# Merging the head of a causal attention into the pipeline before it, and moving its masks off TensorE

## The edit

`step_d(0)` now runs between `step_ab(16)` and `step_ab(17)` on TensorE, ScalarE, VectorE and GpSimd, with the statistics of the first tiles moved to match. S1's mask is written into PSUM by ScalarE (`h_seed`) behind the exponentials of the tile before; the first tile's is still made by matmuls. S2 is computed without a mask, and GpSimd sets the masked part of the exponentials to zero with two `affine_select` (`h_sel`), for which PV waits. TensorE's order at the head of a step becomes value product, PV, S1. The rows of the experts' down weights are split in 2 chunks of 128 and 4 of 112 instead of 5 of 128 and 1 of 64, and ScalarE copies the four, VectorE the two. The GpSimd semaphores `n0_ep` to `n3_ep` become one, `n_ep`, and `step_d` loses an argument.

```diff
@@ -24,8 +24,8 @@
 E = 8
 I = 704
 IH = I // 2
-KI = (I + P - 1) // P
-IR = I - (KI - 1) * P
+KI = 6
+KB = 112
 GU = KD * 2 * I
 WE = GU + KI * D
 NJ = B + E - 1
...
@@ -364,8 +363,8 @@
             load(gu[:, :, 0, :], rows(dr["gateT"][e], KD), "experts_in")
             load(gu[:, :, 1, :], rows(dr["upT"][e], KD), "experts_in")
             wd = W[:, e, GU:WE].rearrange("p (k d) -> p k d", k=KI)
-            load(wd[:, 0:KI - 1, :], rows(dr["downT"][e, 0:(KI - 1) * P, :], KI - 1), "experts_in")
-            load(wd[0:IR, KI - 1, :], dr["downT"][e, (KI - 1) * P:I, :], "experts_in")
+            load(wd[:, 0:2, :], rows(dr["downT"][e, 0:2 * P, :], 2), "experts_in")
+            load(wd[0:KB, 2:KI, :], rows(dr["downT"][e, 2 * P:I, :], KI - 2), "experts_in")
 
         for t in range(B):
             sp.wait_ge(s["b_nTs"], t + 1)
...
@@ -504,11 +504,11 @@
                 pool.wait_ge(s["c_y"], 4 * w + 4)
                 pool.tensor_tensor(h[:, w, :], h[:, w, :], acc[w % 2], ALU.add).then_inc(s["c_acc"], 1)
 
-        def step_d(i, pi):
-            t, w = at(i, 0), at(i, 4)
+        def step_d(i):
+            t, r, w = at(i, 0), at(i, 2), at(i, 4)
             if w is not None:
                 rstd("e1", w % 2, w, 1e-5)
-            for x in ((0, 1, 2, 3) if i == 0 else (i + 3,)):
+            for x in (2,) if i == 0 else (3, 4) if i == 1 else (i + 3,):
                 if x < B:
                     rstd("d0", x % 2, x, 1e-5)
             if t is not None:
@@ -519,11 +519,23 @@
                     rot = slice(H * x, H * (x + 1))
                     pool.tensor_tensor(pad[t % 2][:, x, :, 0:HD], rot_a[:, rot], rot_b[:, rot], ALU.add
                                        ).then_inc(s["d_qf"], 1)
+            if r is not None:
+                for f in range(2):
+                    half = EX1[:, f].rearrange("p j (g q) -> p (j g) q", g=2)
+                    pool.wait_ge(s["h_exp"], 2 * r + f + 1)
+                    pool.affine_select(out=half, in_=half, compare_op=ALU.is_ge, fill=0.0, base=0,
+                                       pattern=[[0, 8], [1, P]], channel_multiplier=-1).then_inc(s["h_sel"], 1)
 
         pool.wait_ge(s["prep"], 3)
-        for i in range(-6, B + 2):
+        for i in range(-6, B):
             step_ab(i)
-        stepped(step_d, B, 5)
+        rstd("d0", 0, 0, 1e-5)
+        rstd("d0", 1, 1, 1e-5)
+        step_ab(B)
+        step_d(0)
+        step_ab(B + 1)
+        for i in range(1, B + 4):
+            step_d(i)
 
         def index(dst, row, j, name):
             pool.tensor_copy(dst, idx_i[:, row, bass.ds(j, 1)]).then_inc(s[name], 1)
...
@@ -741,27 +753,26 @@
         pe.wait_ge(s["small_in"], 16 * 8)
         pe.wait_ge(s["wa"], 2)
         pe.wait_ge(s["wv_s"], 2)
-        for i in range(-6, B + 2):
-            step_ab(i)
 
         def xn_T(t):
 
             pe.wait_ge(s["d_xn"], t + 1)
             if due(t):
                 pe.wait_ge(s["d_vf"], t)
+            else:
+                pe.wait_ge(s["b_x3"], B)
+                pe.wait_ge(s["b_OT"], B)
             transpose(b5[:, D:2 * D], xn[t % 2], KD, "d_T")
 
-        def step_d(i, pi):
+        def step_d(i):
             t, q, r, u, w = (at(i, k) for k in range(5))
 
-            def scores(left, right, k, mask, name):
-                for j in range(4):
-                    masked(PS[:, j, :], mask)
+            def scores(left, right, k, fresh, name):
                 for g in range(4):
                     for j in range(4):
                         rows_ = slice(32 * j, 32 * j + k)
-                        ins = pe.matmul(PS[:, j, g * P:(g + 1) * P], left[rows_, g, :], right[rows_, g, :], start=False,
-                                        stop=True, skip_group_check=True)
+                        ins = pe.matmul(PS[:, j, g * P:(g + 1) * P], left[rows_, g, :], right[rows_, g, :],
+                                        start=fresh and g == 0, stop=True, skip_group_check=True)
                 ins.then_inc(s[name], 1)
 
             def heads_T(bank, src, name):
...
@@ -770,8 +781,13 @@
                                        src[:, 4 * g:4 * g + 4, :].rearrange("p h c -> p (h c)"), ident[:])
                 ins.then_inc(s[name], 1)
 
-            if u is not None:
-                pe.wait_ge(s["h_exp"], 2 * u + 2)
+            if t is not None:
+                pe.wait_ge(s["d_xT"], t + 1)
+                if due(t - 3):
+                    pe.wait_ge(s["h_upd"], t - 3)
+                product(b5[:, 0:D], kt(xT[t % 2]), kt(w_v1), "d_v")
+            if u is not None:
+                pe.wait_ge(s["h_sel"], 2 * u + 2)
                 pe.wait_ge(s["d_rot"], 3 * min(i, B))
                 for g in range(4):
                     for j in range(4):
...
@@ -779,17 +795,15 @@
                         ins = pe.matmul(b4[32 * j:32 * j + 32, g * P:(g + 1) * P], vaug[u % 4][:, 4 * g + j, :],
                                         EX1[:, g // 2, j, lo:lo + P], start=True, stop=True)
                 ins.then_inc(s["h_PV"], 1)
-            if t is not None:
-                pe.wait_ge(s["d_xT"], t + 1)
-                if due(t - 3):
-                    pe.wait_ge(s["h_upd"], t - 3)
-                product(b5[:, 0:D], kt(xT[t % 2]), kt(w_v1), "d_v")
             if r is not None:
                 pe.wait_ge(s["h_qTs"], r + 1)
                 pe.wait_ge(s["h_kTs"], r + 1)
-                if due(2 * r):
-                    pe.wait_ge(s["h_exp"], 2 * r)
-                scores(qT[r % 2], kT[r % 2], HD, mask_qk, "h_S1")
+                if due(r):
+                    pe.wait_ge(s["h_seed"], 2 * r)
+                else:
+                    for j in range(4):
+                        masked(PS[:, j, :], mask_qk)
+                scores(qT[r % 2], kT[r % 2], HD, False, "h_S1")
             if u is not None:
                 pe.wait_ge(s["h_OTs"], u + 1)
                 pe.wait_ge(s["h_qTs"], min(i - 1, B))
...
@@ -822,7 +836,7 @@
                 transpose(b6, en[w % 2], KD, "e_T")
             if r is not None:
                 pe.wait_ge(s["h_qMs"], r + 1)
-                scores(kT[r % 2], qT[r % 2], HD + 1, mask_kq, "h_S2")
+                scores(kT[r % 2], qT[r % 2], HD + 1, True, "h_S2")
             if w is not None:
                 pe.wait_ge(s["e_xT"], w + 1)
                 product(b6[:, D:D + E], kt(eT[0]), kt(w_router), "e_lg")
...
@@ -835,17 +849,25 @@
                     pe.wait_ge(s["e_lgs"], w + 1)
                 if u is not None:
                     pe.wait_ge(s["h_o"], u + 1)
+                if not due(q):
+                    pe.wait_ge(s["c_y"], 4 * B)
+                    pe.wait_ge(s["c_lb"], B)
                 heads_T(b6, pad[q % 2][:, 0], "h_QT")
                 pe.wait_ge(s["d_qf"], 2 * q + 2)
                 if r is not None:
                     pe.wait_ge(s["h_qMs"], r + 1)
                 heads_T(b7, pad[q % 2][:, 1], "h_KT")
 
-        pe.wait_ge(s["masks"], 9)
+        for i in range(-6, B + 1):
+            step_ab(i)
+        pe.wait_ge(s["masks"], 8)
         pe.wait_ge(s["ident_b"], 1)
         pe.wait_ge(s["w1_in"], 16 * 7)
         xn_T(0)
-        stepped(step_d, B, 5)
+        step_d(0)
+        step_ab(B + 1)
+        for i in range(1, B + 4):
+            step_d(i)
 
 
         pe.wait_ge(s["e_lgs"], B)
...
@@ -886,7 +908,7 @@
                 if due(j4):
                     pe.wait_ge(s["f_y"], j4)
                 for k in range(KI):
-                    r = P if k < KI - 1 else IR
+                    r = P if k < 2 else KB
                     w = W[0:r, bass.ds(e, 1), GU + k * D:GU + (k + 1) * D].rearrange("p a d -> p (a d)")
                     ins = pe.matmul(b7[:, 0:D], hT[u][0:r, k, :], w, start=k == 0, stop=k == KI - 1)
                 ins.then_inc(s["f_down"], 1)
@@ -900,13 +922,11 @@
             if j3 is not None:
                 uh = (pi - 3) % 2
                 pe.wait_ge(s["f_hm"], j3 + 1)
-                for bank, name, done in ((b5, "f_Ta", "f_hTa"), (b6, "f_Tb", "f_hTb")):
+                for bank, name, done, w, lo, n_ in ((b5, "f_Ta", "f_hTa", P, 0, 2), (b6, "f_Tb", "f_hTb", KB, 2 * P, 4)):
                     if due(j3):
                         pe.wait_ge(s[done], j3)
-                    for n in range(3):
-                        k = n if bank is b5 else n + 3
-                        w = P if k < KI - 1 else IR
-                        ins = pe.transpose(bank[0:w, n * P:(n + 1) * P], hm[uh][:, k * P:k * P + w], ident[:])
+                    for n in range(n_):
+                        ins = pe.transpose(bank[0:w, n * P:(n + 1) * P], hm[uh][:, lo + n * w:lo + (n + 1) * w], ident[:])
                     ins.then_inc(s[name], 1)
             if j2 is not None:
                 if due(j2):
...
@@ -1044,23 +1064,24 @@
             if i == 1:
                 copy(w_e[:, 1, :], w_e[:, 1, :], "wf_s", scale=col[:, 3:4])
 
-        act.wait_ge(s["w0_in"], 48)
-        for i in range(-6, B + 2):
-            step_ab(i)
 
```

(128 more changed lines are left out.)

## The program it belongs to

```python
def _L1_attn_ref(x, Wq, Wk, Wv, Wo):           # x: layer norm of h; 16 heads of 16
    q, k, v = heads(x @ Wq.T), heads(x @ Wk.T), heads(x @ Wv.T)
    q = _rope_embed(q)
    k = _rope_embed(k)
    scores = jnp.einsum('bhqd,bhkd->bhqk', q, k) / jnp.sqrt(Dh)
    causal = jnp.triu(jnp.full((S, S), neg_inf), k=1)
    attn = jax.nn.softmax(scores + causal, axis=-1)
    out = jnp.einsum('bhqk,bhkd->bhqd', attn, v)
    return out.transpose(0, 2, 1, 3).reshape(B, S, Dm) @ Wo.T

def _L1_ffn_ref(...):                           # 8 experts, width I = 704, top 1 by a router
    for e in range(E):
        g, u = xe @ gate_w[e].T, xe @ up_w[e].T
        ye = (silu(g) * u) @ down_w[e].T
        out = out + where(mask, ye, 0)
```

## Where the time went without the edit

| | |
|---|---|
| median of 3 runs | 855.71 us (855.31 to 856.59) |
| profiled execution, its own time | 854.76 us |
| its span in the profile | 853.0 us |
| PE busy | 735.5 us (86%) |
| DVE busy | 423.2 us (50%) |
| ACT busy | 239.1 us (28%) |
| POOL busy | 315.3 us (37%) |
| chain that ended last | PE 73%, DVE 7%, DMA 5% |

### Profiler output for the unedited kernel

How to read it: one execution, slowest core, us unless ns; L and a number is a source line. 1 busy time by engine, 2 the same in 40 slices (tenths; PEclk the granted TensorE clock), 3 DMA queues, 4 the chain that set the end, 5 groups by cost and what they waited for, 6 DMA issues and landing times.

```text
span 853.0 us, 16451 instructions
## 1 busy us (share of the span) xinstructions
PE 735.5 (86%) x5914; PEld 482.3 (57%) x5915; DVE 423.2 (50%) x933; ACT 239.1 (28%) x527; POOL 315.3 (37%) x563
## 2 busy tenths in 40 slices
PE   1856899998999999986899999998529999999993
PEld 1544565555655655543576667665416666666662
DVE  3755577667776565523566575655342222222221
ACT  1223434433344433331233333333201111111110
POOL 4863455555554332324222222120022343434331
PEclk9987899999999999998999999999659999999997
DMA  7400000000000000005900000000280111111110
GB/s 216 125 14 7 8 7 8 9 1 2 2 3 2 1 2 2 1 2 201 308 27 14 27 26 26 15 26 26 77 271 26 39 44 43 41 45 45 39 33 12
DMA packets 27507, 38.87 MB, mean 46 GB/s; under 512 B 5101, under 2 KB 20654, under 8 KB 27440
## 3 DMA queue, kind: packets, MB, share of 16 engines
q1 hardware_dynamic: 23360, 27.73, 10.0%
q0 software_dynamic: 4080, 10.23, 4.2%
HBM read 31.52 MB, written 7.21 MB: 45 GB/s over the span
## 4 chain that ended last, share of the span: by engine, by line
PE 73%; DVE 7%; DMA 5%; SPq 4%; issue 4%; ACT 3%; POOL 2%; DVEq 0%; POOLq 0%; ACTq 0%
PE PS L591 28%; PE PS L876 14%; PE PS L891 8%; PE PS L763 4%; PE PS L604 4%; PE PS L585 3%; DMA W<-W 3%; SPq L373 3%; PE PS L769 2%; PE PS L630 2%; PE PS L710 2%; PE PS L779 2%; PE PS L909 2%; SPq L325 2%; ACT W L930 2%
## 5 line engine op out<-in xcount | busy, mean ns | idle before, releaser
L591 PE MATMUL PS<-W 128*128 128x256 f32 (+3 forms) x968 | 309.2, 461 | 20.0 <-ACT W L930 7.5
L591 PEld LDWEIGHTS PS<-W 128*128 128x128 f32 x968 | 162.3, 198 | 108.9 <-issue 74.3
L930 ACT ACTIVATE W<-PS 128x256 f32<-128x256 f32 (+2 forms) x210 | 82.3, 408 | 241.2 <-PE PS L585 120.3
L876 PE MATMUL PS<-W,late 128*128 x368 | 121.7, 475 | 1.8 <-DVE late L1482 1.8
L876 PEld LDWEIGHTS PS<-W,late 128*128 128x128 f32 x368 | 67.9, 194 | 40.2 <-issue 11.9
L585 PE MATMUL PS<-ident,W 128*128 128x128 f32 x288 | 50.0, 288 | 22.1 <-DVE W L1144 19.3
L415 POOL TENSOR_SCALAR rs<-mv 128x1 f32<-128x1 f32 x80 | 19.7, 246 | 120.0 <-DVE mv L1136 119.2
L430 POOL TENSOR_TENSOR rs<-rs,neghalf 128x1 f32<-128x1 f32 x96 | 57.0, 594 | 8.0
L585 PEld LDWEIGHTS PS<-ident,W 128*128 128x128 f32 x288 | 33.9, 143 | 43.0 <-issue 27.6
L544 POOL DMA_INDIRECT out<-v_all,si x23 | 23.2, 1009 | 90.0 <-DVE v_all L1458 86.1
L520 POOL TENSOR_TENSOR pad<-W 128x256 f32<-128x256 f32 x32 | 22.5, 725 | 81.2 <-DVE W L1369 81.2
(11 more groups left out here) (168 smaller groups left out, 1044.4 us busy)
## 6 DMA issues: line engine op xcount, KB each, us to landing
W<-in_gateT SPq DMA_DIRECT2D x8, 704.0 KB, 9.7
W<-in_upT SPq DMA_DIRECT2D x8, 704.0 KB, 11.0
W<-in_downT SPq DMA_DIRECT2D x8, 640.0 KB, 10.4
W<-in_L_ffn_We SPq DMA_DIRECT2D x8, 256.0 KB, 6.3
xn_rows<-W SPq DMA_DIRECT2D x16, 128.0 KB, 1.7
h_rows<-h SPq DMA_DIRECT2D x16, 128.0 KB, 1.8
W<-W SPq DMA_DIRECT2D x64, 2.0 KB
W<-in_downT SPq DMA_DIRECT2D x8, 64.0 KB, 11.0
```

Source lines behind the costliest of these rows:

```text
L591: ins = pe.matmul(dst, a, b, start=n == 0, stop=n == len(lhsT) - 1)
L876: ins = pe.matmul(PS[:, 1 + 2 * half + n, 0:IH], xsT[u][:, k, :], w, start=k == 0, stop=k == KD - 1)
L930: act.activation(dst, src, ACT.Copy, **k).then_inc(s[sem], 1)
```

## Timing with the edit

Faster: a run takes 3.8% less time than it did.

The changed kernel takes 823.67 us (median of 4 runs, 820.89 to 824.50), against 856.15 us for the kernel before (4 runs): a ratio of 0.962, 95% interval 0.960 to 0.9641. The forecast was 825 us, between 817 and 835.

A forecast was written before the change was run, and what follows sets the result against it. The prediction took TensorE to set the pace in the causal attention. From 855.7 us it took 29.5 for masks, added 3.5 for new waits and took 5 for the handover: 824.7 us, predicted as 825, between 817 and 835.

The forecast's parts named there:

- the masks' matmuls: Causal attention: removing 15 S1 sets of 0.86 us and 16 S2 sets of 1.04 us from TensorE's chain saves 29.5 us.
- the new work would just fit: Causal step: seeds end 5.2 us after S2 starts, within TensorE's 5.7; the second select ends at 4.4, PV due at 4.7.
- the 2 to 3 us that were allowed: Steady causal steps: new waiting of 0.1 to 0.2 us a step, 2 to 3 us in all.
- The rival: Causal attention: selects at GpSimd's add rate take 2.9 us, the step some 13.9, the kernel about 876 us; slower 0.03.
- The term for the last causal steps: Last causal steps: 1 us more of waiting, since PV has nothing to hide behind there.
- The down chunks: nothing: Experts' down weights: the new split leaves the count of matmuls and transposes alone, so it changes nothing.
- The handover: First transpose to first S1 mask, 13.7 us: with the first causal step run inside the pipeline, some 5 us go.
- The head: The same stretch ahead of the first S1 mask, shortened by merging the first causal step into the pipeline: some 5 us less.

## Review

### Why the prediction was right in its total, and where its terms were not

**The main cause of the 32.5 us is the masks' matmuls, as forecast.** The mask matmuls were on TensorE's critical path: two sets of four in each causal step, 0.86 and 1.04 us, in a step of 12.32 us. With the masks written by ScalarE and cut by GpSimd the step is 10.47 us. With both masks put back as matmuls, and PV ahead of the value product again, the step is 12.32 us again and the kernel takes 847.6 us (843.3 to 852.3) instead of 823.7. That is 24 us by the medians, and about 20 us by the shorter runs. In the traces, the 14 steps from the first S1 to that of tile 14, the last but one, take 171.1 us with the mask matmuls, in the kernel before and with them put back, and 146.6 us without; with the tail, where the clock took some of it back, the causal attention gained 19.9 us.

**That the new work would just fit was right.** The forecast estimated a select at 1.1 us from a GpSimd copy of 1,536 elements; it takes 1.07. The seeds take 1.97 us, as the exponentials do. The selects end 3.2 us after the exponentials start; the weight loads of PV wait 0.5 us for them, and TensorE's matmuls 0.1. A step in the middle lost only 0.05 us of the 1.90 that the masks took, and the first 14 steps together 2.1 of 26.6 us, within the 2 to 3 us that were allowed. The rival, selects at the rate of GpSimd's adds and 876 us, did not come about.

**The term for the last causal steps was mis-sized.** The forecast gave them 1 us, for a PV with nothing to hide behind; with the 2 to 3 us for the steady steps that made 3.5 us of the 29.5 to be given back. It was 9.6 us (29.5 - 19.9), of which 7.5 in the last steps. The step that failed is that these steps were priced as if the clock stayed full. In the profile of the changed kernel the clock granted fell to 1.2 GHz from about 554 us, before the last two S2, instead of at the last one as in the kernel before, and an S2 took 2.02 us instead of 1.22. With 24 useless matmuls in the waits there, the clock stayed at 2.4 GHz through 570 us and the kernel took 816.5 us, 7.2 us less than the changed kernel, with the same waits for VectorE and GpSimd. The Trainium skill, in "TensorE: Matmul & The Clock Gate", under "What's actually happening", says that the clock gate is set by how busy TensorE has been recently; the run with the useless matmuls agrees, with the granted clock at 1.00 where it had been 0.72 and 0.67.

Why the clock falls just there is not shown. The missing mask matmuls are not enough to explain it: with the first causal step no longer inside the pipeline, and no masks on TensorE either, the clock held through tile 14's S2, and from tile 14's S1 to the last logits took 34.2 us, where the kernel before takes 34.3. With the masks put back, it fell early, and the same stretch took 38.3 us, where the changed kernel takes 38.9.

**"The down chunks: nothing" was wrong.** The forecast counted matmuls and transposes, which stay the same, and not the gaps between them. The old last chunk had 64 rows, and TensorE's weight loads stood still for 0.33 us before its two loads and again after them. A step of the 23 routed experts' tiles took 8.59 us with it and takes 8.21 without, which shortened that stage by 9.7 us. With the old chunks put back alone the kernel takes 832.6 us, 8.9 us more by the medians. Some 7 us of it are the chunks': in the traced run 9.8 us in the routed experts, less 3.0 in the wait for their weights. That run lost 4.0 us more ahead of the last logits, where the granted clock was 0.54 between 380 and 385 us instead of 1.00. With chunks of 128 and 96 rows the step is 8.21 us, the same as with 112. The Trainium skill has a rule that fits, in "TensorEngine Tiling (Array Packing)", "Key Properties": changing the tiling mode drains TensorE, and 64 rows is one of its row tilings while 96 and 112 are not. This case's traces agree, with 0.33 us at each change and no gap at 96 or 112. Against this gain, the new shape of the down weights' transfers makes the last of them land 2 to 3 us later after the last logits (24.8 us in the changed kernel, against 21.9 with the old chunks), on the critical path. The forecast had nothing for that either. What drives it in the transfers was not tried.

**The handover was sized right, and hidden in the total.** The forecast had 5 us; the first S1 mask came 4.4 us earlier. But with the merged pipeline run first again, all else as changed, the kernel takes 823.7 us, no more than before that edit: in the traced run of it the clock fell later in the last steps. With the useless matmuls in both, the unmerged head costs 4.2 us (820.7 against 816.5). Nor is the gain steady. The first S1 starts between 408.2 and 408.6 us in the three traces without the merge; with it, at 403.0 and 404.0 us in two and at 405.7, 406.7 and 407.5 us in three others, in which the granted clock was 0.54 to 0.69 between 380 and 385 us. Why it dips in some and not in others was not tried.

**So the total was right because two errors cancelled.** Masks: forecast -26, came -19.9. Down chunks: forecast 0, came -9.7 + 3.1 = -6.6. The head: -5 and -4.4. The sums are -31 and -30.9 us. That the first two miss by 6 to 7 us in opposite directions is luck: they have nothing to do with each other.

### What to carry to other kernels

Matmuls that only write a constant into PSUM are worth moving when TensorE sets the step and the engine that would write it has room in the same loop: add up that loop in time, from S2 through exponentials, selects and seeds, before trusting busy shares. Where TensorE already waits, its clock can fall and take back part of a gain; look at the granted clock in the thin first and last steps of a pipeline, not only in its steady part. And avoid a 64-row chunk beside full ones in a contraction: 2 x 128 + 4 x 112, or 4 x 128 + 2 x 96, have the same number of matmuls as 5 x 128 + 64.

### What was not expected of the hardware

- A change between 128-row and 64-row weights left TensorE's weight loads idle for 0.33 us each way, 0.38 us of each 8.59 us step; between 128 and 112 or 96 rows there was none.
- After TensorE had idled 1.8 us for VectorE's maximum in tile 14's step, the clock fell from 2.4 to 1.2 GHz, and an S2 and a PV took 0.8 us longer each; with useless matmuls in that wait it did not fall, and the kernel was 7.2 us faster. The kernel before idled as long at the same place, and its clock held.
- Where in the last steps the clock falls differs between kernels that do the same work there (34.2 and 38.9 us from tile 14's S1 to the last logits), by as much as the 4 us that the head is worth. With both masks back, two runs were near 843.5 us and two near 852. A difference of under 1% here says little without the granted clock beside it.
